# Cross-attention and routed experts on 8 cores: the context and several weights laid out for SBUF by the host, without turns of the context on TensorE

## What was changed

The host hands over the context with the feature first (tile, feature in chunk, chunk, token), the query, value and output weights in the halves in which they are loaded, the expert keys and the selector with the feature on the partition, and the two biases as they lie in SBUF. The turns of the context and of the selector on TensorE go away: ScalarE and VectorE or GpSimd split the context straight from its raw tile in SBUF, in the place of the low part. Raw key and query weights get places of their own, so their loads wait for nothing. All loads of the start are issued in one fixed order: context 0 and 1, the four key weights, the rest of the context, x, the query weights, the selector, the value weights. The second half of the keys is computed ahead of the queries. The table TIMES is replaced as a whole, so the order of the steps on every engine is another one.

```diff
 RAW_HALF = 2
 SPLIT_BY_DVE = (0, 1, 2, 3, 5, 7, 8, 9)
+CTX_BY_DVE = (0, 2, 3, 4, 6, 7)
 
 RING = 10
...
-STARTUP_JOBS = (("tc", 0), ("tc", 1), ("tc", 2), ("tc", 3), ("k", 0, 0), ("k", 1, 0), ("k", 2, 0), ("k", 3, 0), ("tx", 0),
-                ("tx", 1), ("tc", 4), ("tc", 5), ("tx", 2), ("tc", 6), ("tc", 7), ("tx", 3), ("k", 0, 1), ("q", 0, 0), ("k", 1, 1), ("q", 1, 0))
-STARTUP_BANKS = (0, 1, 2, 3, 4, 0, 1, 7, 2, 3, 4, 0, 1, 2, 3, 4, 0, 1, 2, 3)
-FIRST_STEPS = (("job", "tc", 0), ("job", "tc", 1), ("first", 0, 0), ("first", 0, 1), ("job", "tc", 2), ("first", 0, 2),
-               ("job", "tc", 3), ("first", 0, 3), ("first", 1, 0), ("first", 1, 1), ("first", 1, 2),
-               ("job", "k", 0, 0), ("job", "k", 1, 0), ("job", "k", 2, 0), ("job", "k", 3, 0))
-FILL_JOBS = (("k", 2, 1), ("k", 3, 1), ("v", 0), ("v", 1), ("v", 2), ("v", 3), ("v", 4),
+STARTUP_JOBS = (("k", 0, 0), ("k", 1, 0), ("k", 2, 0), ("k", 3, 0), ("k", 0, 1), ("tx", 0), ("tx", 1), ("k", 1, 1),
+                ("tx", 2), ("tx", 3), ("k", 2, 1), ("k", 3, 1), ("q", 0, 0), ("q", 1, 0))
+STARTUP_BANKS = (0, 1, 2, 3, 4, 0, 1, 7, 2, 3, 4, 7, 0, 3)
+FIRST_STEPS = (("first", 0, 0), ("first", 0, 1), ("first", 0, 2), ("first", 0, 3), ("first", 1, 0), ("first", 1, 1),
+               ("first", 1, 2), ("job", "k", 0, 0), ("job", "k", 1, 0), ("job", "k", 2, 0), ("job", "k", 3, 0))
+FILL_JOBS = (("v", 0), ("v", 1), ("v", 2), ("v", 3), ("v", 4),
              ("q", 2, 0), ("q", 3, 0), ("tx", 4), ("tx", 6), ("tx", 5), ("tx", 7), ("q", 0, 1), ("q", 1, 1), ("v", 5),
              ("v", 6), ("v", 7), ("q", 2, 1), ("q", 3, 1))
 JOBS = STARTUP_JOBS + FILL_JOBS
 JOBS_ON_TWO = 6
 SCORES_ON_THREE = 84
 VALUES_ON_FOUR = 32
-WARM = {("job", "tc", 0): 7, ("job", "tc", 1): 1, ("first", 0, 0): 6}
+WARM = {("first", 0, 0): 12}
...
     table = {
-        "job": list(FIRST_STEPS) + in_parts("begin", "job", JOBS[8:], lambda job: 1 if job[0] in ("tc", "tx") else PARTS),
+        "job": list(FIRST_STEPS) + in_parts("begin", "job", JOBS[GROUPS:], lambda job: 1 if job[0] == "tx" else PARTS),
...
         kq = at(0, "kq", [P, GROUPS, 2, KEYS + BLK], F32R)
-        c_in0, c_in1 = at(36, "c_in0", [P, TB, D]), at(58, "c_in1", [P, TB, D])
-        x_in0, sel_raw = at(66, "x_in0", [P, TB, D]), at(78, "sel_raw", [NE, D])
+        x_in0, sel_raw = at(66, "x_in0", [P, TB, D]), at(78, "sel_raw", [P, C, NE])
         c_t = [at(106 + 16 * n, f"c_t_{part}", [P, NT, C, P], F32R) for n, part in enumerate(("hi", "lo"))]
+        c_raw = at(122, "c_raw", [P, NT, C, P])
+        k_raw, q_raw = at(90, "k_raw", [P, C, D]), at(164, "q_raw", [P, 2, C, D // 2])
...
 
         def raw_of(name, half):
-            if name == "k":
-                return raw_rows[:, half // 2, half % 2 * D:half % 2 * D + D]
-            return raw_rows[:, weight_number(name, half) % 2].rearrange("p (c n) -> p c n", c=C if name == "q" else RAW_HALF)
+
+            if name in ("k", "q"):
+                return half_of(name, half, k_raw if name == "k" else q_raw)
+            return raw_rows[:, half].rearrange("p (c n) -> p c n", c=RAW_HALF)
+
+        def wait_context(eng, tiles):
+
+            by_dve = sum(t in CTX_BY_DVE for t in range(max(tiles) + 1))
+            eng.wait_ge(c_lo_dve, by_dve)
+            eng.wait_ge(c_lo_pool, max(tiles) + 1 - by_dve)
+
+        def split_context(eng, t):
+            eng.wait_ge(c_hi, t + 1)
+            return eng.tensor_tensor(c_t[1][:, t], c_raw[:, t], c_t[0][:, t].bitcast(F32), ALU.subtract)
 
...
-                eng.wait_ge(job_full, max(nth("job", "tc", NT - 1), nth("job", "tx", TB - 1)))
-                eng.wait_ge(sel_turned, 1)
+                eng.wait_ge(job_full, nth("job", "tx", TB - 1))
+                eng.wait_ge(sel_split, 2)
             eng.wait_ge(transposed, u + 1)
...
                 def load_raw_weight(name, half):
-                    number = weight_number(name, half)
-                    sp.dma_start(raw_of(name, half),
-                                 half_of(name, half, weight_in[name].rearrange("(c p) n -> p c n", p=P))
-                                 ).then_inc(got_raw[number % 2], 16)
+                    sp.dma_start(raw_of(name, half), weight_in[name][half]).then_inc(got_raw[half], 16)
 
                 def load_c(t):
-                    sp.dma_start(c_in[t // TB][:, t % TB, :], ctx_in[0, t * P:(t + 1) * P, :]).then_inc(got_c[t], 16)
+                    sp.dma_start(c_raw[:, t], ctx_in[t]).then_inc(got_c[t], 16)
...
                 def load_bias(n, src):
-                    sp.dma_start(bias[n][:], src.rearrange("(c p) -> p c", p=P),
-                                 allow_slow_non_contiguous=True).then_inc(got_bias[n], 16)
-
-                load_c(0)
-                load_c(1)
-                load_k_piece(0)
-                load_k_piece(1)
-                load_c(2)
-                load_k_piece(2)
-                load_c(3)
-                load_k_piece(3)
+                    sp.dma_start(bias[n][:], src).then_inc(got_bias[n], 16)
+
+                for t in range(2):
+                    load_c(t)
+                for c in range(C):
+                    load_k_piece(c)
+                for t in range(2, TB):
+                    load_c(t)
                 load_bias("k", bk)
+                for t in range(TB, NT):
+                    load_c(t)
+                for pair in range(2):
+                    load_x(pair)
                 load_bias("q", bq)
+                for half in range(2):
+                    load_q_half(half)
+                sp.dma_start(sel_raw[:], sel).then_inc(got_sel, 16)
+                for half in range(2):
+                    load_raw_weight("v", half)
                 for it in items:
                     kind, args = it[0], it[1:]
                     if kind == "load_tokens":
                         for half in range(2):
                             wait_weight_lo(sp, weight_number("v", half))
                         load_x(args[0])
-                    elif kind == "load_context":
-                        for t in range(TB, NT):
-                            load_c(t)
-                    elif kind == "load_x":
-                        load_x(args[0])
-                    elif kind == "load_sel":
-                        sp.dma_start(sel_raw[:], sel).then_inc(got_sel, 16)
                     elif kind == "load_rest":
                         sp.dma_start(bias_v[:], bv.partition_broadcast(P)).then_inc(got_const, 16)
                         sp.dma_start(bias_o[:], bo.partition_broadcast(P)).then_inc(got_const, 16)
                         sp.dma_start(scale_col[:], route_scale.partition_broadcast(P)).then_inc(got_const, 16)
                     elif kind == "load_weight":
 
-                        number = weight_number(*args)
-                        for earlier in ((0, 1), (2, 3))[number - C] if number < C + 2 else (number - 2,):
-                            wait_weight_lo(sp, earlier)
-                        if args[0] == "o":
-                            sp.wait_ge(job_full, nth("job", "tx", NT - 1))
+                        wait_weight_lo(sp, weight_number("v", args[1]))
+                        sp.wait_ge(job_full, nth("job", "tx", NT - 1))
                         load_raw_weight(*args)
...
+                    elif kind == "c_lo" and args[0] not in CTX_BY_DVE:
+                        split_context(pool, args[0]).then_inc(c_lo_pool, 1)
...
-                    if kind == "weight":
+                    if kind == "c_hi":
+                        t = args[0]
+                        act.wait_ge(got_c[t], 16)
+                        act.copy(c_t[0][:, t], c_raw[:, t]).then_inc(c_hi, 1)
+                    elif kind == "weight":
                         name, half = args
-                        number = weight_number(name, half)
                         if name == "o":
                             act.wait_ge(job_full, nth("job", "v", NT - 1))
                         elif name == "v" and half == 0:
                             act.wait_ge(job_full, nth("job", "k", GROUPS - 1, 1))
                         if name == "k":
                             act.wait_ge(got_k[half], 16)
+                        elif name == "q":
+                            act.wait_ge(got_q[half], 16)
                         else:
-                            act.wait_ge(got_raw[number % 2], 16 * ((number - C) // 2 + 1))
+                            act.wait_ge(got_raw[half], 16 * (1 + (name == "o")))
                         act.copy(half_of(name, half, w[name][0]), raw_of(name, half)).then_inc(weight_hi, 1)
...
+                    elif kind == "c_lo" and args[0] in CTX_BY_DVE:
+                        split_context(dve, args[0]).then_inc(c_lo_dve, 1)
                     elif kind == "sel_split":
-                        turned = sel_bank[:, 0:C * NE].rearrange("p (c e) -> p c e", c=C)
-                        dve.wait_ge(sel_turned, 1)
```

(146 more changed lines are left out.)

54 lines of the change are left out of this document (6 added, 48 removed), and 194 rows, old and new, of the table TIMES.

## The computation

```python
# x (8, 1024, 512), ctx (8, 1024, 512); 16 heads of 32; window of 128 to each side
n = layernorm(x)
q, k, v = n @ Wq + bq, ctx @ Wk + bk, ctx @ Wv + bv        # W: (512, 512)
scores = einsum('bhqd,bhkd->bhqk', heads(q), heads(k)) / sqrt(32)
probs = softmax(where(abs(key - query) <= 128, scores, -1e9))
x = x + merge(einsum('bhqk,bhkd->bhqd', probs, heads(v))) @ Wo + bo
n = layernorm(x)
p = sigmoid(einsum('btd,ed->bte', n, expert_sel))          # 16 experts, 4 per token
gate = top4(p) / sum(top4(p)) * route_scale
h = relu(einsum('btd,edh->bteh', n, keys))                 # keys (16, 512, 128)
x = x + sum over the 4 chosen experts of gate * (h @ values)   # values (16, 128, 512)
```

## Baseline

| | us |
|---|---|
| median of 3 runs | 387.19 (386.85 to 387.31) |
| span of the profiled execution, slowest core | 385.0 (cores 382.6 to 385.0) |
| TensorE (PE) busy | 375.6 (98%) |
| VectorE (DVE) busy | 286.1 (74%) |
| ScalarE (ACT) busy | 192.6 (50%) |
| GpSimd (POOL) busy | 180.1 (47%) |
| share of TensorE in the chain that ended last | 85% |

### Its profile

How to read it: one execution, slowest core, us unless ns; L and a number is a source line. 1 busy time by engine, 2 the same in 40 slices (tenths; PEclk the granted TensorE clock), 3 DMA queues, 4 the chain that set the end, 5 groups by cost and what they waited for, 6 DMA issues and landing times.

```text
span 385.0 us, 7118 instructions; the slowest of 8 cores (382.6 to 385.0 us)
## 1 busy us (share of the span) xinstructions
PE 375.6 (98%) x2266; PEld 299.3 (78%) x2266; DVE 286.1 (74%) x734; ACT 192.6 (50%) x482; POOL 180.1 (47%) x228
## 2 busy tenths in 40 slices
PE   7979999999999999999999999999999999999996
PEld 6967778776868787767888787788877888888884
DVE  3593786898869989979889677359777965765566
ACT  3272692589796895765566375212232332332220
POOL 2112273255534677765465555535633445445350
PEclk9998999999999999999999999999999999999999
DMA  7754628000487579158141215411332252545302
GB/s 194 214 169 143 113 74 247 1 3 3 165 174 185 150 206 216 39 94 207 50 93 47 78 60 163 121 46 41 97 65 74 83 154 67 132 139 136 85 0 111
DMA packets 38037, 42.71 MB, mean 111 GB/s; under 512 B 3424, under 2 KB 22880, under 8 KB 38000
## 3 DMA queue, kind: packets, MB, share of 16 engines
q1 hardware_dynamic: 37136, 40.68, 40.1%
q10 hardware_dynamic: 864, 1.57, 1.1%
HBM read 34.90 MB, written 6.82 MB: 108 GB/s over the span
## 4 chain that ended last, share of the span: by engine, by line
PE 85%; DVE 5%; DMA 3%; issue 2%; ACT 2%; SPq 1%; DVEq 0%; POOL 0%; ACTq 0%
PE bank L1183 22%; PE bank L1208 21%; PE bank L1106 10%; PE bank L1049 8%; PE bank L1145 6%; PE bank L1058 6%; PE bank L1126 5%; PE bank L1071 3%; PE bank L1090 3%; DMA x_in<-x_dram 3%; ACT probs L753 1%; PE bank L1163 1%; PE bank L1155 1%; DVE kq L846 1%; DVE ln_st L833 1%
## 5 line engine op out<-in xcount | busy, mean ns | idle before, releaser
L687 POOL TENSOR_SCALAR probs<-probs,row_inv 128x384 f32<-128x384 f32 (+1 forms) x128 | 72.4, 581 | 77.5 <-DVE row_inv L881 77.5
L968 DVE SCALAR_TENSOR_TENSOR x<-bank,gates,x 128x512 f32<-128x512 f32 x128 | 89.9, 743 | 15.1 <-PE bank L1208 14.4
L753 ACT ACTIVATE probs<-neg_scores,neg_max 128x384 f32<-128x384 f32 (+1 forms) x128 | 74.8, 589 | 12.0 <-DVE neg_max L872 10.9
L872 DVE CUSTOM_DVE_ANT_0 neg_scores<-bank,window 128x384 f32<-128x384 f32 (+1 forms) x128 | 62.8, 516 | 9.4 <-PE bank L1071 4.3
L705 POOL TENSOR_TENSOR values_lo<-raw_expert,values_hi 128x512 fp32r<-128x512 f32 x32 | 41.5, 1297 | 58.9 <-ACT values_hi L791 58.9
L1106 PE MATMUL bank<-ident,probs 128*128 128x128 f32 x352 | 51.8, 277 | 0.4 <-ACT probs_t L525 0.4
L799 ACT ACTIVATE active_hi<-bank 128x512 fp32r<-128x512 f32 x32 | 19.2, 599 | 65.3 <-PE bank L1183 49.0
L705 POOL TENSOR_TENSOR keys_lo<-raw_expert,keys_hi 128x512 fp32r<-128x512 f32 x32 | 41.4, 1294 | 21.1 <-ACT keys_hi L791 21.1
L1208 PE MATMUL bank<-values_hi,active_hi 128*128 128x512 f32 x128 | 50.8, 397 | 0.4 <-DVE x L968 0.4
L1183 PE MATMUL bank<-x_t_hi,keys_hi 128*128 128x512 f32 x128 | 51.1, 399 | 0.0
L1183 PE MATMUL bank<-x_t_hi,keys_lo 128*128 128x512 f32 x128 | 50.0, 390 | 0.0
(11 more groups left out here) (127 smaller groups left out, 667.1 us busy)
## 6 DMA issues: line engine op xcount, KB each, us to landing
raw_expert<-L_ffn_keys_dram SPq DMA_DIRECT2D x32, 256.0 KB, 3.0
raw_expert<-L_ffn_values_dram SPq DMA_DIRECT2D x32, 256.0 KB, 2.7
stack_k<-k_scratch SPq DMA_DIRECT2D x12, 320.0 KB, 8.7
stack_q<-q_scratch SPq DMA_DIRECT2D x12, 256.0 KB, 5.9
c_in<-ctx_dram SPq DMA_DIRECT2D x8, 256.0 KB, 8.1
x_in<-x_dram SPq DMA_DIRECT2D x4, 512.0 KB, 9.0
k_scratch<-k_stage SPq DMA_DIRECT2D x4, 512.0 KB, 8.6
q_scratch<-q_stage SPq DMA_DIRECT2D x4, 512.0 KB, 4.1
```

The source lines that it names most:

```text
L687: pool.tensor_scalar(p, p, row_inv[:, u % RING:u % RING + 1], 1.0, ALU.mult, ALU.mult).then_inc(normed, 1)
L753: act.activation(probs[:, u % RING, lo:hi], neg_scores[:, u % NSM, lo:hi], ACT.Exp, bias=neg_max[:, u % RING:u % RING + 1], scale=-1.0, ac ...
L872: dve.tensor_tensor_reduce(out=neg_scores[:, u % NSM, lo:hi], in0=bank[score_ring(u)][:, lo:hi], in1=window[:, lo:hi], scale=-SCALE, scala ...
L968: dve.scalar_tensor_tensor(out=x2[blk][:, t, :], in0=bank[value_ring(n * TB + t)][:], scalar=gates[:, blk, t, e:e + 1], in1=x2[blk][:, t, ...
```

## Measured

The edit cost 1.7% of the run time.

The changed kernel takes 393.29 us (391.52 to 396.35, 4 runs); the kernel before, beside it, 387.08 us (386.85 to 387.31). The ratio is 1.017, with a 95% interval of 1.0125 to 1.0214: slower by about 6 us, where 379.5 us (375.5 to 383.5) were forecast. The profiled execution took 394.82 us, its slowest core 393.0 us.

A forecast was written before the change was run, and what follows sets the result against it. TensorE was taken to bound the kernel (busy 375.6 of 385.0 us). Context turns 3.7 + selector turns 0.4 + hole 2.1 + low clock 1.5 = 7.7 us; 387.2 - 7.7 = 379.5 us, between 375.5 and 383.5.

The forecast's parts named there:

- TensorE bounds the kernel: Whole kernel: TensorE busy 375.6 of 385.0 us; a microsecond taken from its stream in the first 30 us comes off the end.
- 24 turns of context tiles: Start of the kernel: 24 of 32 context turns on TensorE count as saved, at 153 ns each, 3.7 us.
- the selector: Start of the kernel: its four small turns on TensorE go away, 0.4 us.
- two risks: Key products no longer fill under first softmax chains, waits may return; TensorE may idle up to 2 us before first product.
- the hole of 2.1 us: 25 to 30 us: TensorE idles because late x, layer norm and low parts delay turned queries; winning it back gives 2.1 us.
- the 1.5 us of low clock behind it: The 5 us behind the TensorE hole of 25 to 30 us: granted clock 0.66; a stream without hole wins 1.5 us.
- the strongest counter-case: Attention: VectorE sets the pace, TensorE starves, eating the 7.7 us and 2 more: 389 us; chance of slower 0.06.

## Looking back

### Why the prediction was wrong

**That TensorE bounds the kernel was right.** It is busy for 377.6 of 393.0 us after the change, so a wait in its stream counts.

**That the turns come off the end was right as a mechanism.** The prediction gave 3.7 us for 24 turns of context tiles and 0.4 us for the selector. Put back into a full stream, 24 turns cost 2.7 us (391.7 against 388.9 us). Between two cores at full clock, one before and one after, all removed turns are worth 4.9 us.

**The step that failed: the new order was taken to cost nothing.** The forecast summed what goes away; of what the replanned orders add it named two risks and priced them at nothing. The kernel came out 6 us slower instead of 7.7 us faster because three places in the new order make TensorE wait, and its clock falls behind each of them on four to six of the eight cores. With all three mended by small changes of order and eight more warm-up products, and nothing else, the changed kernel fell from 394.1 to 385.8 us on one chip. This is the main cause:

1. *The last store of the queries, the largest.* It is issued behind six loads of a score stack and lands 12.3 us later. VectorE has to wait for it before it may write the normalized tile of the second layer norm into the same place, and TensorE waits for that tile: on the slowest core 3.1 us idle, then two windows of 5 us at a granted clock of 0.65 and 0.67. With the store alone put ahead of the loads the wait was 0.2 us, the clock stayed at 1.00 on all eight cores, and the kernel took 388.9 us, where the changed kernel took 393.3 and 394.1 us in two other comparisons, the latter on another chip. Its price stands in the traces: the same 500 products around that place take 81.9 to 82.0 us on every core of the five profiled runs with the store moved, and 87.0 and 87.9 us on the slowest cores of the two without. So the late store cost the slowest core 5.1 and 6.0 us. It did not hit every core alike (1.1 us on the luckiest), but the slowest counts.
2. *The gap before the first product.* All 12 warm-up products stood in one block at the start, and TensorE then idled 1.9 us for the first key weight, where it had idled 0.7 us; the clock fell to 1.2 GHz (0.50) on four of the eight cores. On the slowest core of another run it idled 5.0 us, and that core was up to 5.3 us behind the earliest one after 100 products. It had been named as a risk, and was left out of the sum. Eight more warm-up products, with the store moved too, brought about 1.2 us (388.9 to 387.7).
3. *A new hole ahead of the turns of x.* TensorE takes its instructions in order, and the turns of x tiles 2 and 3 stand ahead of 24 key products that wait for nothing. VectorE normalizes these tiles only behind the low part of a key product that TensorE has just finished. So TensorE idled 2.1 us at 28.7 us on all eight cores, and the clock fell behind it on six of them. With the layer norm taken ahead as well the kernel took 385.8 us instead of 387.7, the latter on the other chip; 1.4 us of the hole stayed on six of the cores, as VectorE is busy without a break there.

**A second step failed: the hole of 2.1 us and the 1.5 us of low clock behind it were put down to x, and counted as won.** The trace of the kernel before puts 1.5 of the 2.1 us ahead of a key product that waited for the low part of the last context tile. The change did remove this wait. But the same 2.1 us came back one step on, in place 3 of the list, so that these 3.6 us were not won. That the two holes are equally long is a coincidence.

**The rest of the expected gain was lost in the attention, though not as the strongest counter-case had it.** That case was VectorE setting the pace and TensorE starving, 389 us. Even with all three places mended, the kernel takes 385.8 us, where the kernel before takes 385.7 us in a single run on the same chip and 386.8 us on the other. Between cores at full clock, the same number of attention and value-projection products costs 2.8 us more in the new order, where TensorE changes from one kind of product to another 352 times instead of 330. That these changes are what costs it was not tried.

**What the loss does not need.** The profiled run showed a granted clock of 0.81 for 11 to 14 us on all eight cores, some 2.4 us each by the clock; on the two cores whose clock did not fall otherwise the products there took 1.4 us longer. It looked like the answer. The same kernel, run again on a chip where it did not come, took 394.1 us. It may still have added 1 to 2 us to the first comparison: in none of the four runs there did any core's mean clock exceed 0.995, while elsewhere the best core mostly reached 0.999 or 1.000. And on the slowest core of the second comparison the first key weight came later. Holding x and the later weights back, so that the DMA queue is less full at the start, raised the time by 3.4 us with the store moved; it also brought x later, so what the full queue costs by itself stays open.

### What to carry to other kernels

When a change replans orders, go through every wait on a DMA that guards a reused buffer and ask what now stands ahead of it in the same queue: on the slowest core one store that slipped behind six loads cost 5.1 us, as much as all removed turns brought (4.9 us). Before counting a hole as won, look up which instruction waits in it and on what. An engine that runs in order profits from free work only if this work stands ahead of the waiting instruction; where it stands behind, the hole stays as long as it was. Price a wait of TensorE by its idle time and the low clock that follows (3.1 us of idle time cost 5.1 us here), on the slowest core, not the median one, and run the same kernel a second time, on another chip if you can, before you explain a clock.

### What the runs showed of the hardware

- A third level of the granted clock, 0.81, held for 11 to 14 us between 16 and 33 us on all eight cores in one profiled run, while TensorE worked through dense products with the DMA engines mostly full (shares of 0.98 and 1.01 from 20 to 30 us). It was in none of the six other profiled runs of this kernel and its variants, on two chips. The Trainium skill, "TensorE: Matmul & The Clock Gate", in its part on the clock gate, tells of a peak-current limiter that takes a die to 13/16 of the clock when three of its cores run dense matmuls. The level agrees (13/16 is 0.8125); that all eight cores had no such stretch in the second run of the same kernel, and that all ran at 1.00 from 160 to 380 us in the first while TensorE was 99% busy, says that such a load does not always bring it. What decides it here stays open.
- The same part of the Trainium skill says that the throttled state is the default and "activity releases the throttle". The traces agree: a clock of 0.50 stood only behind an idle spell of TensorE (1.9 us near 6 us, 2.1 us at 28.7 us, 3.1 us at 149.5 us) or at the kernel's end, and it went back up while TensorE worked on. After the same 2.1 us it came on six cores and not on the other two, so equal waits have unequal prices.
- The landing of the first key weight can differ a lot between cores: the first key product started between 7.3 and 11.0 us on the eight cores of one run (between 7.6 and 8.4 us in another run of the same kernel). The profile of a single core does not show this.
